# The first row of an attention and expert kernel: a new order of work, weight pieces waited for one by one, two low parts moved to VectorE

## The chip, the cores and the metric

One core of one Trainium2 chip. The metric is the device time of one execution in microseconds, the median of several runs.

## What is computed

For each of 16 rows (batch entries) of 1024 tokens by 256 features, in float32: the row is normalised, and to the row itself are added a causal attention (one head of 256) and a layer of 16 experts, of which four are chosen for each token:

```python
xn = _layernorm(x, axis=-1)
q, k, v = xn @ Wq, xn @ Wk, xn @ Wv
scores = jnp.einsum('bqe,bke->bqk', q, k) / jnp.sqrt(256)
weights = jax.nn.softmax(jnp.where(causal, scores, -jnp.inf), axis=-1)
attention = jnp.einsum('bqk,bke->bqe', weights, v)
sel_probs = jax.nn.sigmoid(jnp.einsum('btd,ed->bte', xn, expert_sel))
_, sel_index = jax.lax.top_k(sel_probs, 4)      # values normalised to sum 1
scores_all = jax.nn.relu(jnp.einsum('btd,edh->bteh', xn, keys))
values_all = jnp.einsum('bteh,ehv->btev', scores_all, values)
out = x + attention + (chosen values_all * gate).sum(experts)
```

## The kernel before

Every matrix product is made of three: each operand is split in a high part, rounded by ScalarE, and a low part, source less high part, and TensorE adds high by high, high by low and low by high. So each operand, weights included, passes ScalarE (rounding) and then VectorE or GpSimd (subtraction) before TensorE may read it.

The order of the work is written out by hand. `FRONT` and `FIRST` (from L44) hold row 0, `ROW` holds rows 1 to 14 and `LAST` row 15; each is a string of tokens, `WORK` is their sequence, and every engine walks through it and does the steps that are its own, in that order. So a step that waits on an engine holds all later steps of that engine. The tokens that matter here, with the row's number left out:

- T: turning of two normalised tiles by TensorE into `xt`; N: normalising by VectorE; X: product of the query and key weights into one matrix; XS: its scaling and rounding.
- V, Q: value and query products. F: forming of raw sums for the Strassen-like expert products (three 128x512 VectorE instructions, L801 to L803); FH, FL: their high and low parts.
- C0 to C3: choice of the experts on VectorE (L913 to L931). G: turning of the gates by TensorE (L1033), then a copy by VectorE; GW: the gates are written to DRAM by SyncE, GS: a spread of them back to all partitions, two DMAs for each unit.
- B0 to B8: rounding of nine weight pieces by ScalarE, of which 0 to 6 are up-weight factors (`FACTORS` is 7) and 7 and 8 the down weights in two halves (`PIECES` is 9). The raw halves lie in `hid` and `kept`, the raw up weights in `xres`, the raw weight sums in `prob` and `gates`, each of which is used for something else later.
- S: scores (and VectorE's row maximum), E: exponential, I and Z: division by the row sum, TP: VectorE's turning in squares, PW and PR: the round trip of the turned squares through DRAM on SyncE's queue, PH and PL: high and low part of what came back, A: attention product.
- P01 to P37: expert products (group, number), W, O, K: ScalarE's keeping of sums, Y, J: VectorE's additions, U: gating on VectorE (L869), H and L: high and low part of a unit (low parts of odd units on GpSimd, L579), D: down product (L1138).
- M+: statistics of the next row, XL: its load, XR: a residual load, R and RS: residual sum and store.

In row 0 some things are done before the sequence. SyncE issues all input loads, then waits until the fifth low part is done and loads four residual pieces, writes the gates, waits for all seven factor low parts and issues the spreads of units 0 to 3. GpSimd does low parts and weight sums in one block: that of the value weights, that of the query-key matrix, four weight sums (L572), then nine low parts (L560). The first expert product P01 waits until all nine are done:

```python
pool.wait_ge(up_in, 16)
pool.wait_ge(a_full, DC)
...
for n in range(PIECES):
    experts_low(n)
...
if r == 0 and g == 0:
    pe.wait_ge(experts_lo, PIECES)
```

PSUM banks are given out by `assign_banks` from the sequence: a ring of four banks in `FRONT`, then three; a step that takes a bank waits until its last user is through.

## Time and profile before

| | us |
|---|---|
| median of 3 runs | 1346.44 (1344.71 to 1348.46) |
| the profiled execution | 1339.3 |
| its span | 1337.3 |

| engine | busy us | share |
|---|---|---|
| TensorE | 1300.1 | 97% |
| TensorE weight loads | 1196.1 | 89% |
| VectorE | 1162.6 | 87% |
| ScalarE | 701.5 | 52% |
| GpSimd | 237.3 | 18% |

The page comes from one profiled execution. An engine's busy time is the union of its instructions; the lists of waits say what released an engine after idle time. The granted clock is a share of TensorE's full speed, 1.00 for 2.4 GHz and 0.50 for 1.2 GHz. Row 0 fills the first 100 us or so of the span; its end overlaps with the beginning of row 1.

### The profile page before, as it was taken

What the parts mean: (1) busy time and instruction counts of PE and PEld (TensorE: products, weight loads), DVE (VectorE), ACT (ScalarE), POOL (GpSimd) and SP (SyncE); (2) the same over time, 40 slices, a digit from 0 to 9 for tenths busy, and PEclk for the clock granted to TensorE, in tenths of its full rate; (3) what the DMA queues carried; (4) which work ended last, traced back from release to release, by engine and by line L of the source; (5) the groups of instructions that cost most, each with busy time, mean ns of one, the idle gap of its engine ahead of it and who ended that gap; (6) DMA issues with size and microseconds to landing.
All of it is one profiled execution on the core that took longest, in us unless ns stands there. A gap on an engine that the chain in (4) does not pass through costs nothing.

```text
span 1337.3 us, 24636 instructions
## 1 busy us (share of the span) xinstructions
PE 1300.1 (97%) x8491; PEld 1196.1 (89%) x8491; DVE 1162.6 (87%) x2594; ACT 701.5 (52%) x1424; POOL 237.3 (18%) x179
## 2 busy tenths in 40 slices
PE   5799999999999999999999999999999999999998
PEld 4698998989989899998989989899898999989998
DVE  7898998989989898898989989899898988989765
ACT  4464554645546455554645645455464555546453
POOL 5311211111120121211112111111211211111011
PEclk8899999999999999999999999999999999999999
DMA  3465646556565666655566466664656666566545
GB/s 129 149 188 164 189 138 194 165 181 192 147 191 153 185 184 188 185 160 175 164 196 191 141 186 181 178 190 149 193 151 186 184 188 184 159 181 176 151 142 155
DMA packets 199676, 230.14 MB, mean 172 GB/s; under 512 B 48256, under 2 KB 148608, under 8 KB 199552
## 3 DMA queue, kind: packets, MB, share of 16 engines
q1 hardware_dynamic: 161744, 180.33, 46.7%
q10 hardware_dynamic: 37808, 48.24, 11.2%
q8 instruction: 68, 1.11, 0.4%
q14 instruction: 56, 0.46, 0.1%
HBM read 157.17 MB, written 71.30 MB: 171 GB/s over the span
## 4 chain that ended last, share of the span: by engine, by line
PE 77%; DMA 9%; SPq 6%; DVE 5%; ACT 1%; issue 1%; POOL 0%; ACTq 0%; DVEq 0%
PE ps_acc L1140 8%; PE ps_acc L1142 8%; PE ps_acc L1138 8%; PE ps L993 7%; PE ps L995 7%; PE ps L994 7%; PE ps L1117 7%; PE ps L1118 6%; PE ps L1119 6%; DMA prob<-square_scratch 5%; PE ps_acc L1074 4%; SPq L463 4%; PE ps_acc L1075 4%; PE ps_acc L1076 4%; SPq L497 2%; DMA gate_scratch<-plus_space 1%
## 5 line engine op out<-in xcount | busy, mean ns | idle before, releaser
L579 POOL TENSOR_TENSOR h_lo<-hid,h_hi 128x512 fp32r<-128x512 f32 x128 | 181.6, 1419 | 966.7 <-ACT h_hi L593 966.7
L1142 PE MATMUL ps_acc<-dn_hi,h_lo 128*128 128x256 f32 x1024 | 289.5, 283 | 0.0
L1140 PE MATMUL ps_acc<-dn_lo,h_hi 128*128 128x256 f32 x1024 | 289.4, 283 | 0.0
L1138 PE MATMUL ps_acc<-dn_hi,h_hi 128*128 128x256 f32 x1024 | 289.1, 282 | 0.2 <-DVE h_lo L875 0.2
L593 ACT ACTIVATE h_hi<-hid 128x512 fp32r<-128x512 f32 x256 | 160.6, 628 | 137.3 <-DVE hid L869 74.5
L1138 PEld LDWEIGHTS ps_acc<-dn_hi,h_hi 128*128 128x128 f32 x1024 | 195.2, 191 | 8.1 <-DVE h_lo L875 0.8
L1140 PEld LDWEIGHTS ps_acc<-dn_lo,h_hi 128*128 128x128 f32 x1024 | 195.5, 191 | 6.2
L1142 PEld LDWEIGHTS ps_acc<-dn_hi,h_lo 128*128 128x128 f32 x1024 | 195.5, 191 | 0.0
L1074 PE MATMUL ps_acc<-v_hi,pt_hi 128*128 128x256 f32 x576 | 163.8, 284 | 8.2 <-DVE pt_lo L849 8.2
L1076 PE MATMUL ps_acc<-v_hi,pt_lo 128*128 128x256 f32 x576 | 162.6, 282 | 0.0
L1075 PE MATMUL ps_acc<-v_lo,pt_hi 128*128 128x256 f32 x576 | 162.6, 282 | 0.0
L634 ACT ACTIVATE prob<-ps,neg_max 128x128 f32<-128x128 f32 (+7 forms) x128 | 94.6, 739 | 78.2 <-DVE neg_max L898 48.7
L993 PE MATMUL ps<-xt_hi,q_hi 128*128 128x512 f32 (+4 forms) x384 | 131.2, 342 | 0.0
L994 PE MATMUL ps<-xt_lo,q_hi 128*128 128x512 f32 (+4 forms) x384 | 131.1, 341 | 0.0
L995 PE MATMUL ps<-xt_hi,q_lo 128*128 128x512 f32 (+4 forms) x384 | 131.0, 341 | 0.0
L849 DVE TENSOR_TENSOR pt_lo<-prob,pt_hi 128x128 fp32r<-128x128 f32 (+7 forms) x128 | 99.1, 775 | 30.6 <-ACT pt_hi L593 28.4
L869 DVE SCALAR_TENSOR_TENSOR hid<-ps,gates 128x512 f32<-128x512 f32 x128 | 87.9, 686 | 42.5 <-PE ps L1119 41.9
L1074 PEld LDWEIGHTS ps_acc<-v_hi,pt_hi 128*128 128x128 f32 x576 | 109.7, 190 | 16.7 <-DVE pt_lo L849 13.6
L593 ACT ACTIVATE pt_hi<-prob 128x128 fp32r<-128x128 f32 (+7 forms) x128 | 87.1, 680 | 66.6 <-DMA prob<-square_scratch 44.9
L641 ACT ACTIVATE prob<-prob,row_inv 128x128 f32<-128x128 f32 (+7 forms) x128 | 99.0, 774 | 37.9 <-DVE row_inv L890 37.9
L845 DVE STREAM_TRANSPOSE prob<-prob 128x128 f32<-128x128 f32 (+7 forms) x128 | 99.0, 773 | 20.5 <-ACT prob L641 17.8
L869 DVE SCALAR_TENSOR_TENSOR hid<-hid,gates 128x512 f32<-128x512 f32 x128 | 115.6, 903 | 0.8 <-DMA gates<-gate_scratch 0.5
(125 smaller groups left out, 3101.9 us busy)
## 6 DMA issues: line engine op xcount, KB each, us to landing
gates<-gate_scratch SPq DMA_DIRECT2D x512, 128.0 KB, 3.4
out<-xres ACTq DMA_DIRECT2D x64, 256.0 KB, 4.2
xp<-in_xs ACTq DMA_DIRECT2D x15, 1024.0 KB, 4.8
square_scratch<-xp SPq DMA_DIRECT2D x120, 128.0 KB, 2.3
xp<-square_scratch SPq DMA_DIRECT2D x30, 512.0 KB, 5.3
xres<-in_x ACTq DMA_DIRECT2D x60, 256.0 KB, 3.2
square_scratch<-prob SPq DMA_DIRECT2D x64, 128.0 KB, 3.3
prob<-square_scratch SPq DMA_DIRECT2D x16, 512.0 KB, 5.5
```

The lines of the kernel that those rows point to most:

```text
L579: nc.gpsimd.tensor_tensor(h_lo[:, 1], hid[:, 1], h_hi[:, 1].bitcast(F32), ALU.subtract).then_inc(h_low_odd, 1)
L593: return nc.scalar.activation(to, of, ACT.Copy)
L869: nc.vector.scalar_tensor_tensor(out=hid[:, u % 2], in0=(chain, sums, hid[:, 0], hid[:, 1])[n], scalar=0.0, in1=gates[:, n], op0=ALU.max, ...
L993: nc.tensor.matmul(out_ap, s_hi, m_hi, start=(m == 0), stop=False)
L994: nc.tensor.matmul(out_ap, s_hi, m_lo, start=False, stop=False)
L995: ins = nc.tensor.matmul(out_ap, s_lo, m_hi, start=False, stop=(m == n - 1))
L1074: nc.tensor.matmul(to, hi, v_h, start=opens and kt == 0, stop=False, skip_group_check=True)
L1075: nc.tensor.matmul(to, hi, v_l, start=False, stop=False, skip_group_check=True)
L1076: ins = nc.tensor.matmul(to, lo, v_h, start=False, stop=closes and kt == i, skip_group_check=True)
L1138: nc.tensor.matmul(to, hi, dn_hi[:, hc], start=opens and t == 0, stop=False, skip_group_check=True)
L1140: nc.tensor.matmul(to, hi, dn_lo[:, hc], start=False, stop=False, skip_group_check=True)
L1142: ins = nc.tensor.matmul(to, lo, dn_hi[:, hc], start=False, stop=closes, skip_group_check=True)
```

## The change

Only row 0 is touched.

- `FRONT` and `FIRST` are in a new order. Among much else: normalising pair 3 stands ahead of T0's low part and pair 2 ahead of T1's, X0 stands between T0 and T1, V0 comes first, P01 and S0 come before G, Q2 after P06, P02 and S1; PH0 stands before H1 where it stood behind it; S3 stands before P05.
- GpSimd does the first two weight sums before the query-key low part, and no low parts of the down weights. These are done by VectorE, in new steps BL7 and BL8. `hid` may be written by the first gating after BL7, `kept` by the first keeping after BL8, and the first down products wait for them.
- Each of the first group's products waits for its own weight piece and those before it.
- SyncE does nothing ahead of the sequence beyond the input loads: writing of the gates and the first spreads are steps of it (GW, GS0 to GS3), and residual loads of row 0 are steps of ScalarE's queue (XR0 to XR3).

```diff
...
 FRONT = """
-T0 T1 N3 N2 X0 X1 XS V1 V3 T3 T2 V2 V0 F B0 B1 V7 V6 B2 V5 V4 C0 C1 B3 C2 FH2 C3 B4 B5 Q3 B6 B7 Q1 Q0 G B8 FL2
+N3 T0 N2 X0 T1 X1 T3 XS T2 V0 V1 V7 F V4 B7 V6 V5 FH2 FL2 V3 V2 C0 C1 B0 B1 Q0 B2 Q1 B3 Q3 C2
 """
 FIRST = """
-Q2 FH1 FH3 FL1 FH4 FL3 FL4 S0 S1 XL+ E0 I0 P01 P02 Z0 P06 W0 TP0 E1 U0 S2 I1 P05 H0 O0 P07 L0 Y0 Z1 TP1 P03 PW0 U1
-U2 H1 S3 PR0 P04 PW1 PH0 L1 J0 M+04 D0 P11 H2 U3 PL0 K1 GS4 PR1 L2 D1 P16 D2 E2 H3 N+1 I2 N+0 Z2 GS5 P12 L3 A0 TP2
...
+B4 P01 C3 B5 FH1 S0 FH3 G FL1 B6 FL3 GW GS0 FH4 E0 P06 FL4 B8 XL+ P02 I0 GS1 Z0 S1 GS2 TP0 E1 BL7 I1 Q2 Z1 BL8 W0 S2
+U0 S3 TP1 PW0 H0 P05 O0 P07 L0 PR0 P03 Y0 PH0 U1 H1 GS3 U2 PL0 E2 D0 PW1 XR3 L1 H2 A0 P04 M+04 PR1 J0 I2 L2 U3 Z2
+TP2 D1 N+0 GS4 PH1 H3 PL1 N+1 P11 D2 TV+0 K1 XR1 P12 P16 PW2 L3 U4 XR0 E3 D3 GS5 W1 P15 A1 O1 M+48 GS6 P13 U5 P17
...
 """
 ROW = """
 M+04 P01 S0 K0 P06 W0 E0 P02 U0 PR-7 H0 S1 P05 I0 O0 N+0 Z0 TP0 L0 Q3 P03 P07 Y0 U1 D0 PH-7 H1 XR1 PL-7 E1 U2 L1 S2
...
         rest = token[len(kind):]
         at = r + rest.count("+") - rest.count("-")
         number = rest.lstrip("+-")
-        if kind in ("X", "B"):
+        if kind in ("X", "B", "BL"):
             work.append((kind, int(number)))
         elif kind == "XS":
             work.append((kind,))
...
         w_lo = sem("w_lo")
         experts_hi = sem("experts_hi")
         experts_lo = sem("experts_lo")
+        values_hi = sem("values_hi")
+        values_lo = sem("values_lo")
         stats_done = sem("stats_done")
         aggr_done = sem("aggr_done")
         var_ready = sem("var_ready")
...
             def load_ahead(n, tiles, into):
                 sp.dma_start(xp[:, tiles], one_row(rows, n)[:, tiles]).then_inc(into, 16)
-            def load_residual(n, k):
-                pair = slice(2 * k, 2 * k + 2)
-                sp.dma_start(xres[:, pair], one_row(rows, n)[:, pair]).then_inc(xres_in[k], 16)
-
             def spread_gates(r, u):
                 g, n = u // 4, u % 4
...
             def next_gates(r, u):
-                sp.wait_ge(h_ready, NU * r + u - 3)
+                if r == 0 and u < 4:
+                    sp.wait_ge(w_lo, 2)
+                    sp.wait_ge(experts_lo, FACTORS)
+                else:
+                    sp.wait_ge(h_ready, NU * r + u - 3)
                 spread_gates(r, u)
             def write_gates(r):
...
                 sp.wait_ge(p_left[i % 2], 16 * BANDS * (HALF * r + i // 2 + 1))
                 squares_back(prob[:, i % 2, 0:(i + 1) * P], i + 1, i % 2, p_back[i % 2])
-            sp.wait_ge(experts_lo, 5)
-            for k in range(NBLK):
-                load_residual(0, k)
-            write_gates(0)
-            sp.wait_ge(w_lo, 2)
-            sp.wait_ge(experts_lo, FACTORS)
-            for u in range(4):
-                spread_gates(0, u)
             for step in WORK:
                 kind = step[0]
                 if kind == "GW":
...
             inverse_deviation(0, 0)
             weight_low(1, flat(wv_lo), wvs_raw, flat(wv_hi))
             inverse_deviation(0, 1)
-            weight_low(2, flat(a_lo), a_raw, flat(a_hi))
             pool.wait_ge(up_in, 16)
-            pool.wait_ge(a_full, DC)
             for n, (to, a, b, op) in enumerate(up_sums):
                 if n > 1:
                     pool.wait_ge(weight_sums, n)
+                if n == 2:
+                    weight_low(2, flat(a_lo), a_raw, flat(a_hi))
+                    pool.wait_ge(a_full, DC)
                 nc.gpsimd.tensor_tensor(to, a, b, op).then_inc(weight_sums, 1)
-            for n in range(PIECES):
+            for n in range(FACTORS):
                 experts_low(n)
             def odd_unit_low(r, u):
...
                 _, hi, src = piece(n)
                 if n >= FACTORS:
                     act.wait_ge(dn_in[n - FACTORS], 16)
-                elif n in (2, 3, 4):
+                    copy(hi, src).then_inc(values_hi, 1)
+                    return
+                if n in (2, 3, 4):
                     act.wait_ge(up_in, 16)
                 else:
                     act.wait_ge(weight_sums, {0: 1, 1: 2, 5: 3, 6: 4}[n])
...
             def keep_sum(r, g):
                 act.wait_ge(products, product_done(r, g, 6))
+                if r == 0 and g == 0:
+                    act.wait_ge(values_lo, 2)
                 if r or g:
                     act.wait_ge(sum21, GROUPS * r + g)
                 copy(kept[:, 0], sums).then_inc(sum_kept, 1)
...
             def next_residual(r, k):
-                wait_apart(act, stored[k], 16 * r, passed)
+                if r:
+                    wait_apart(act, stored[k], 16 * r, passed)
+                else:
+                    act.wait_ge(experts_lo, 5)
                 pair = slice(2 * k, 2 * k + 2)
                 act.dma_start(xres[:, pair], one_row(rows, r)[:, pair]).then_inc(xres_in[k], 16)
...
                 dve.wait_ge(ring_full, job_done(*job))
                 nc.vector.tensor_copy(gate_t[:], bank_of(job)[:, 0:P]).then_inc(ring_free, 1)
+            def values_low(n):
+                lo, hi, src = piece(n)
+                dve.wait_ge(values_hi, n - FACTORS + 1)
+                nc.vector.tensor_tensor(lo, src, hi.bitcast(F32), ALU.subtract).then_inc(values_lo, 1)
+
             def gated(r, u):
                 g, n = u // 4, u % 4
...
                     dve.wait_ge(sum22, GROUPS * r + g + 1)
                 else:
                     dve.wait_ge(sum21, GROUPS * r + g + 1)
+                if r == 0 and u == 0:
+                    dve.wait_ge(values_lo, 1)
                 dve.wait_ge(gates_in[n], 32 * (GROUPS * r + g + 1))
                 nc.vector.scalar_tensor_tensor(
                     out=hid[:, u % 2], in0=(chain, sums, hid[:, 0], hid[:, 1])[n], scalar=0.0, in1=gates[:, n],
...
                     choose(*step[1:])
                 elif kind == "G":
                     take_gates(step)
+                elif kind == "BL":
+                    values_low(step[1])
                 elif kind == "F":
                     form_sums(step[1])
                 elif kind == "FL":
...
                     if g == 0:
                         pe.wait_ge(sum_lo, LOW_NUMBER["FL", r, m])
                 to, opens = (chain if n in (1, 2, 4, 7) else sums), n in (1, 7)
+                if r == 0 and g == 0:
+                    pe.wait_ge(experts_lo, left + 1)
                 if n == 1:
                     bank_free(("P", r, g, n))
                     if g == 0:
                         turned(pe, ring_free, xt_low, r, range(2))
-                    if r == 0 and g == 0:
-                        pe.wait_ge(experts_lo, PIECES)
                 elif n == 2:
                     if r or g:
                         pe.wait_ge(seeded, GROUPS * r + g)
...
                 g, n = u // 4, u % 4
                 hc, half, piece = g + (4 * (n // 2)), HALF_OF[n], ("D", r, u)
+                if r == 0 and u < 4:
+                    pe.wait_ge(values_lo, u // 2 + 1)
                 pe.wait_ge(h_low_odd if u % 2 else h_low, (NU * r + u) // 2 + 1)
                 for b in range(2):
                     k = 2 * half + b
```

## Rows read from the trace of the kernel before

**Rows 1.** The page, part 1: engine, busy us (share of the span), instructions
```profile
PE 1300.1 (97%) x8491; PEld 1196.1 (89%) x8491; DVE 1162.6 (87%) x2594; ACT 701.5 (52%) x1424; POOL 237.3 (18%) x179
```

**Rows 2.** Busy time by stretch: length, each engine's busy us (instructions), granted clock, DMA share, GB/s
```profile
0.00:100.00 100.00, 78.77 (x444) 68.91 (x445) 83.06 (x190) 50.44 (x109) 35.54 (x29) 0.93 0.50 155
```

**Rows 3.** TensorE's waits, first 120 us: total us, times, longest us
```profile
PE ps L1018 <- DVE xp L773: 10.4, 2, 9.5
PE ps_acc L1033 <- DVE logit_space L931: 4.8, 1, 4.8
PE ps L993 <- DVE v_lo L791: 3.4, 1, 3.4
```

**Rows 4.** Busy time by stretch, four single microseconds, for the granted clock (PEclk)
```profile
26.00:27.00 1.00, 0.13 (x1) 0.13 (x1) 1.00 (x3) 0.48 (x1) 1.00 (x1) 0.57 0.00 0
32.00:33.00 1.00, 1.00 (x4) 0.73 (x4) 0.97 (x13) 0.60 (x1) 1.00 (x2) 0.52 0.23 76
36.00:37.00 1.00, 0.00 (x0) 0.00 (x0) 0.70 (x3) 0.00 (x0) 1.00 (x2) 0.69 0.07 24
43.00:44.00 1.00, 1.00 (x8) 0.98 (x8) 1.00 (x3) 1.00 (x3) 0.00 (x0) 0.90 0.17 55
```

**Rows 5.** TensorE in order of time: start us, length us, line, operation
```profile
33.46 0.40 PE L994 MATMUL ps_acc<-xt_lo,a_hi 128*128 128x512 f32 x1
33.69 0.39 PE L995 MATMUL ps_acc<-xt_hi,a_lo 128*128 128x512 f32 x1
38.88 0.45 PE L1033 MATMUL ps_acc<-ident,logit_space 128*128 128x128 f32 x1 [4.80 <-DVE logit_space L931]
...
57.56 0.39 PE L1138 MATMUL ps_acc<-dn_hi,h_hi 128*128 128x256 f32 x1 [0.16 <-DVE h_lo L875]
```

**Rows 6.** GpSimd in order of time
```profile
18.66 2.56 POOL L572 TENSOR_TENSOR prob<-xres 128x512 f32<-128x512 f32 x2
27.58 3.77 POOL L560 TENSOR_TENSOR up_lo<-xres,up_hi 128x512 fp32r<-128x512 f32 x3
36.15 2.33 POOL L560 TENSOR_TENSOR dn_lo<-kept,dn_hi 128x1024 fp32r<-128x1024 f32 x1
```

**Rows 7.** VectorE in order of time
```profile
21.47 1.67 DVE L801 TENSOR_TENSOR xp<-xp 128x512 f32<-128x512 f32 x1
27.73 1.21 DVE L913 TENSOR_SCALAR plus_space<-logit_space 128x128 f32<-128x128 f32 x1
34.56 1.65 DVE L929 TENSOR_SCALAR gate_max<-gate_sum 128x8 f32<-128x8 f32 x1
47.02 0.65 DVE L869 SCALAR_TENSOR_TENSOR hid<-ps,gates 128x512 f32<-128x512 f32 x1
```

**Rows 8.** Line L802 after 100 us: durations min/median/max in ns
```profile
L802 DVE TENSOR_TENSOR xp<-xp x14: 678/679/680, 173.1 to 1229.2; 128x512 f32<-128x512 f32 x14
```

**Rows 9.** Issues of the first 60 us (KB each, us to landing), and VectorE's timeline
```profile
xres<-in_keys SPq DMA_DIRECT2D x1, 1024.0 KB, 7.8
...
58.33 1.70 DVE L773 TENSOR_SCALAR xp<-xp,meanvar,rstd 128x256 f32<-128x256 f32 x2
```

**Rows 10.** Groups by line and form: total busy us, mean ns, idle before
```profile
L849 DVE TENSOR_TENSOR pt_lo<-prob,pt_hi 128x1024 fp32r<-128x1024 f32 x16 | 19.6, 1225 | 19.5 <-ACT pt_hi L593 19.5
```

**Rows 11.** SyncE's queue in order of time
```profile
42.38 5.09 SPq L463 DMA_DIRECT2D gates<-gate_scratch  x8
47.52 2.01 SPq L497 DMA_DIRECT2D square_scratch<-prob  x4
53.05 0.34 SPq L501 DMA_DIRECT2D prob<-square_scratch  x1
```

**Rows 12.** ScalarE in order of time, with the idle time before and its releaser
```profile
51.14 0.63 ACT L593 ACTIVATE h_hi<-hid 128x512 fp32r<-128x512 f32 x1 [1.66 <-DVE hid L869]
54.83 0.31 ACT L593 ACTIVATE pt_hi<-prob 128x128 fp32r<-128x128 f32 x1 [3.06 <-DMA prob<-square_scratch]
```

**Rows 13.** Busy time by stretch, the end of the first row's work
```profile
80.00:110.00 30.00, 29.98 (x201) 27.55 (x200) 28.23 (x68) 16.92 (x39) 3.98 (x3) 1.00 0.45 133
```

13 lines of the change are left out of this document (6 added, 7 removed).

## Prediction

> **What bounds the kernel now.** I read the page first: TensorE is busy 97% of the span [rows 1]. Then the stretches: of the 37.2 us in which TensorE is idle (1337.3 less 1300.1), 21.2 lie in the first 100 us [rows 2], so from about 80 us on the kernel is bound by TensorE, and whatever TensorE gains or loses in the first 80 us stays to the end. Then TensorE's waits in the first 120 us [rows 3]: beside the lead-in (9.5 us up to the first transpose, which the change leaves alone) there are two large ones, 3.4 us before the first query product Q, and 4.8 us before the turning of the gates G, where VectorE's choice of experts ends last. Then the clock [rows 4]: it falls from full (2.4 GHz) to half (1.2 GHz) at the end of each of these two waits and comes back at 33.0 and 43.2. TensorE issues a 512-wide matmul every 0.23 us at full clock [rows 5], twice that at half. So 26.9 to 33.0 and 38.9 to 43.2 run at half speed and lose 3.0 and 2.1 us against full speed. All that the change could win is thus 21.2 - 9.5 + 5.1 = 16.8 us, or 1.2% of the time; later rows issue the same instructions in the same order.
>
> The waits have one cause behind them. GpSimd computes without a break from 18.7 to 38.5 (sums of the expert weights, seven low parts of the up weights at 1.26 us, two of the down weights at 2.3) [rows 6], and the VectorE instructions that lie beside it take turns with it. The first forming of sums F takes 1.67 us [rows 7] where the same kind later takes 0.68 [rows 8]; choice C0's addition takes 1.21, and inside choice C3 the clamp of only eight numbers takes 1.65 [rows 7]. A VectorE instruction of this kind waits for GpSimd's current one and then runs.
>
> The Trainium skill, page "SBUF — State Buffer", section "Who interferes with whom", states this as an exclusive lock, held for the whole instruction, between GpSimd and a VectorE instruction with two SBUF inputs or in a two-port mode. The rows agree. By this rule a 1024-wide GpSimd instruction costs the waiting VectorE instruction up to 2.3 us and a 512-wide up to 1.3, so that dropping the two wide ones saves the choice up to 1.0 us for each collision.
>
> **The change, part by part.** Sums are against the profiled execution (span 1337.3, time 1339.3); the median of the runs, 1346.4, is 7.1 higher, and I carry that offset over unchanged.
>
> *Front (to 26 us).* X0 comes before T1, and normalising pairs 3 and 2 come forward. GpSimd's first two weight sums no longer wait for the query-key low part but for the keys, which land 7.8 us after their issue at 4.83 [rows 9], at 12.6. They run 12.6 to 15.2, beside normalising pair 2, which at 13.7 meets them. Such a pair took 1.70 us beside GpSimd [rows 9] and its two instructions may each lose a turn: pair 2 ends between 14.4 (no collision) and 15.9 (one turn each); I take 15.9, since F shows strict turns. TensorE idles 1.2 us from 14.7. T3, T2 and the V products follow, ScalarE now being behind (T3, query-key scaling, T2, four V copies in turn). V7's low part ends at 22.0, F starts there, about 0.6 us later than before (21.47 [rows 7]). But GpSimd has nothing after its fourth sum (23.1) until B0, which ScalarE reaches at 26.8. So F is one collision (22.0 to 23.7) and two instructions at 0.6: it ends at 24.9 instead of 26.4. V4's low part at 25.3 frees the bank of V2; Q0 starts at 26.1, against 26.9, with waits of 1.0 and 1.2 us behind it in place of 3.4. I expect full clock: Q0, Q1, Q3 (18 matmuls x 0.23) end at 30.2 instead of 33.9 (the last was issued at 33.69 [rows 5]).
>
> *Choice and G.* Before, VectorE went from C0's start at 27.7 [rows 7] to G's start at 38.9 [rows 5] with nothing in between, 11.2 us. Now C0 starts at 27.3, three low parts of Q (0.63 each, as [rows 8] has for a subtraction of this width, 1.9) stand inside the chain, and GpSimd's seven low parts run from 27.4, when B0 is done, to 36.4 or 36.8. Against 11.2 + 1.9 I take off 1.0 for C0's addition, which comes just ahead of the first low part, and 2.0 in C3: its last product now meets one short turn at most where it met the second wide one, and its first subtraction and the clamp meet 1.3 us turns instead of 2.3. That is 27.3 + 11.2 + 1.9 - 3.0 = 37.4; with a collision at C0 37.9. G starts at 37.4 instead of 38.9, in bounds of 36.4 (no collision in C3) and 39.5 (two turns of 1.3 more, less what they share). A wait for each weight piece lets P01 (0.23 x 6) and S0 (0.7) go first, at 31.3; before, the first product waited for all nine pieces, but it stood behind G, Q2, S0 and S1 and these pieces were ready at 38.5 [rows 6], before G, so the wait by itself held nothing up. They fill 2.1 us of TensorE. It then idles 3.9 us, and I expect the clock to fall again for 4 to 6 us (loss 2.1 to 3.0). The queue behind G is P06, P02, S1, Q2: all TensorE work waits behind this in-order step, as before.
>
> *Down weights.* GpSimd loses 4.7 us at its end [rows 6]. VectorE gains two 1024-wide subtractions; the nearest row, 1024-wide pt_lo, gives 1.22 us each [rows 10], 2.4 us together, or up to 2.5 each if each met a 1.3 us GpSimd step, which sets the upper end at 5.0. By then GpSimd is idle, so I take 2.4. They sit before gated unit U0, and keeping the sum (W0), on which P05 waits, waits for the second. VectorE after C3: S0 0.65, G copy 0.3, three low sums 1.9, S1 (which comes at 41.8 because of the half clock), transpose, BL7 (to 44.1), Q2's low part, BL8 (to 46.2), S2, U0 at 47.0. Before, U0 started at 47.02 [rows 7]. So VectorE's 1.5 us lead is paid back by the two subtractions. P05 starts at 46.9 (before 47.5). TensorE has S3 (1.4 us) done beyond what it had before, a lead of about 2 us here.
>
> *SyncE's queue.* Four residual loads leave it for ScalarE's queue, each 0.4 us of ScalarE there, one of them (XR3) ahead of rounding H2; this costs at most 0.4 and was nothing for SyncE, which issued them in idle time. Gates are written at 38.7; the three first spreads (1.27 each) end at 44.3 instead of eight DMAs from 42.4 to 47.5 [rows 11]. Then PW0 (2.0), and PR0, which came 3.5 us after PW0's last issue [rows 11]: 49.8 here, landed 51.6. The fourth spread moves behind PR0, issued at 50, for U3 at 55: hidden.
>
> *What is late next.* In the new order rounding PH0 stands before H1 on ScalarE; before it stood behind [rows 12]. H1 thus waits for the round trip: 51.9 to 52.5 (before 51.1 to 51.8), and L1 on GpSimd, J0 and P11 follow: D1 54.2 to 55.6, P11 to 56.3, D2 (twelve matmuls, 0.12 each) to 57.8, with P16 (0.7) still to do and A0 (0.4) done ahead; before, D2 started at 57.6 [rows 5] and ended at 59.0. Net lead: 0.9 to 1.4 us. The rest of the row has 1.6 us idle in TensorE and I leave it as it is.
>
> The sum is the same thing counted otherwise: idle plus clock loss, beyond the lead-in, was 11.7 + 5.1 = 16.8; it becomes 1.2 + 1.0 + 1.2 + 1.1 + 3.9 to the turning of G, 3.0 in small waits to 57, 1.6 later and 2.5 clock loss, 15.5. Gain 1.3 us: profiled time 1338.0, median 1345.1.
>
> **Rivals.** *A, the clock holds.* If the choice ends toward 36.4, or the clock does not fall in the wait for G, P06 to Q2 run at full speed. S1 then comes 1.3 us earlier, the subtractions with it, and 2.5 us of clock loss go. For it: one of the two idle stretches is gone and the other is shorter (3.9 against 4.8). Against it: the clock fell already within a wait of 3.4 us [rows 3, 4]. Gain 1.3 + 2.5 = 3.8, with no small waits lost 5.5: 1341 to 1342.6. The Trainium skill, page "TensorE: Matmul & The Clock Gate", section "What's actually happening", says that the point of transition varies from run to run by where it falls; no run here shows that yet, and by it rival A could hold in one execution and not in the next.
>
> *B, the round trip blocks ScalarE (slower).* Before, PH0 started at 54.83 after 3.1 us of waiting [rows 12]. If the round trip keeps its old time, because the next row's 1 MB load is now issued at 41 and shares the engines with it, H1 goes from 51.1 to 55.1, L1 ends at 57.4, D1 at 58.9, P11 at 59.6 and D2 at 61.1, 2.4 us later than before by the same count: median 1348.8. It turns from gain to loss once the tile lands after about 52.9. For it: the order of the two steps is plain in the text. Against: SyncE reaches PW0 3 us earlier.
>
> *C, VectorE takes it back.* From 80 to 110 VectorE is busy 28.2 of 30 us [rows 13], so it can take in only 1.8 us more of lead; a TensorE that is ahead by more waits there. It caps A at about 1.8 us of gain and leaves the forecast as it is: 1344.6 to 1346.4. That the change does nothing to the end at all is the upper end of this.
>
> **How the numbers follow.** Forecast with C: 0.60 (gain 0 to 3). A: 0.23. B: 0.17. The likeliest gives 1345.1. Two in ten may lie outside: low 1340.8 (all of A), high 1348.8 (B's own time). About 0.3%, 4 us, is what can be told from no change. Faster by more: most of A's upper half and a little of the forecast, 0.20. Slower by more: B with a still later landing, 0.08. Within: 0.72.
>
> **What would show it.** In the new trace: G's wait about 3.9 us and its start near 37.4; no half clock from 26 to 33, half clock from 37 to about 42; F in about 2.9 us; each down subtraction 1.2 us on VectorE near 43 and 45; gates out near 38.7; H1 released by PH0's DMA near 52. I am wrong if G starts below 36 or above 39.5, if the clock stays full, or if TensorE idles more than 2 us between 57 and 110.

## The result, and the profile after

| | before | after |
|---|---|---|
| median of the runs, us | 1345.2 (6 runs, 1344.0 to 1348.5) | 1337.0 (6 runs, 1335.4 to 1340.9) |
| the profiled execution, its span | 1339.3, 1337.3 | 1336.1, 1334.2 |

After over before is 0.9940, 95% interval 0.9922 to 0.9958: 8.2 us faster, where 1.3 were forecast with 1340.8 as the lower end. The two profiled executions differ by 3.2 us only. That of before was an unusually fast one: of 30 later runs of before on one chip only two took as little (median 1343.7, 1335.4 to 1349.2). So the base of the forecast was one execution from the fast end, and the 7.1 us that it carried over as an offset were not an offset but spread; for the changed kernel the same difference, median less profiled execution, is 0.9 us.

The page of after, part 1 (engine, busy us, share, instructions), and busy time by stretch (length, busy us of TensorE, its weight loads, VectorE, ScalarE, GpSimd, granted clock, DMA share, GB/s):

```profile
PE 1298.0 (97%) x8491; PEld 1192.9 (89%) x8491; DVE 1162.0 (87%) x2596; ACT 700.2 (52%) x1424; POOL 230.6 (17%) x177
```

```profile
0.00:100.00 100.00, 78.96 (x466) 68.58 (x467) 82.69 (x198) 52.26 (x118) 29.52 (x27) 0.98 0.50 148
```

TensorE's busy time falls by 2.1 us against [rows 1] and its idle time in the first 100 us hardly moves, 21.2 to 21.0 [rows 2]. What moves is the clock and when things are done. TensorE's waits in the first 120 us (total us, times, longest):

```profile
PE ps L1029 <- DVE xp L775: 9.4, 1, 9.4
PE ps L1044 <- DVE logit_space L940: 3.2, 2, 3.0
PE ps L1128 <- ACT ps L588: 1.9, 2, 1.5
PE ps_acc L1029 <- DVE xp L775: 1.7, 1, 1.7
...
PE ps L1128 <- POOL up_lo L554: 0.8, 1, 0.8
```

These answer [rows 3]: the wait of 3.4 us before the first query product is gone, that before the gates (L1044 now) is 3.0 instead of 4.8, and three are new: 1.7 us before the turning of T3 (L1029 into `ps_acc`), 0.8 before P01's weight piece, and 1.5 at 56.4 us, where P12 waits for ScalarE's step K1. K1 stands on ScalarE behind rounding PH1, and PH1 waited 2.3 us for the second round trip. The granted clock around the gates, third column from the right:

```profile
36.00:38.00 2.00, 2.00 (x8) 1.59 (x7) 2.00 (x5) 1.41 (x3) 0.00 (x0) 0.63 0.13 39
38.00:40.00 2.00, 2.00 (x9) 1.81 (x9) 0.79 (x5) 0.40 (x1) 0.00 (x0) 0.52 0.41 53
40.00:42.00 2.00, 2.00 (x11) 1.52 (x9) 1.77 (x5) 1.51 (x4) 0.00 (x0) 1.00 1.01 406
```

One half-clock stretch is left in this column, from 36.5 to 40.1; [rows 4] had two, over 10 us together. The column reads 1.00 from the start on, but the durations of the first products do not bear it out. The products X in before, eight in one go, and in after, four and four:

```profile
12.45 3.60 PE L1150 MATMUL ps<-gates 128*128 128x256 f32 x8
```

```profile
10.35 1.91 PE L1163 MATMUL ps<-gates 128*128 128x256 f32 x4
12.77 1.03 PE L1163 MATMUL ps<-gates 128*128 128x256 f32 x4
```

The first four in after, and all eight in before, run at about half the rate of the last four in after. By such durations TensorE came to its full rate at about 12 us in after and 16 in before, and at about 14 and 17.6 in the second traces of the two below. The new order, with X0 ahead of T1, keeps TensorE busy from 9.4 to 13.8 us, where before it idles 0.9 us ahead of T1. Neither the prediction nor an experiment took this stretch apart, so its share of the gain is open.

VectorE in order of time, as in [rows 7] (start us, length us; L803 and L804 are the first two of the three that form the sums F, L922 is choice C0, L938 the clamp and L940 the last product of C3, L862 the two new subtractions, L878 the first gating):

```profile
20.94 0.68 DVE L803 TENSOR_TENSOR xp<-xp 128x512 f32<-128x512 f32 x1
21.54 1.79 DVE L804 TENSOR_TENSOR xp<-xp 128x512 f32<-128x512 f32 x1
...
26.21 0.22 DVE L922 TENSOR_SCALAR plus_space<-logit_space 128x128 f32<-128x128 f32 x1
...
33.46 0.56 DVE L938 TENSOR_SCALAR gate_max<-gate_sum 128x8 f32<-128x8 f32 x1
34.53 0.93 DVE L940 SCALAR_TENSOR_TENSOR logit_space<-plus_space,route_sb,gate_inv 128x128 f32<-128x128 f32 x1 [0.16 <-DVE gate_inv L939]
...
40.19 1.18 DVE L862 TENSOR_TENSOR dn_lo<-hid,dn_hi 128x1024 fp32r<-128x1024 f32 x1
...
42.29 1.22 DVE L862 TENSOR_TENSOR dn_lo<-kept,dn_hi 128x1024 fp32r<-128x1024 f32 x1
...
44.31 0.69 DVE L878 SCALAR_TENSOR_TENSOR hid<-ps,gates 128x512 f32<-128x512 f32 x1
```

GpSimd, as in [rows 6]: seven low parts, and nothing behind them.

```profile
26.44 2.54 POOL L554 TENSOR_TENSOR up_lo<-prob,up_hi 128x512 fp32r<-128x512 f32 x2 [3.66 <-ACT up_hi L588]
28.94 3.79 POOL L554 TENSOR_TENSOR up_lo<-xres,up_hi 128x512 fp32r<-128x512 f32 x3
32.68 2.54 POOL L554 TENSOR_TENSOR up_lo<-gates,up_hi 128x512 fp32r<-128x512 f32 x2
```

SyncE's queue, as in [rows 11], and ScalarE's rounding PH0 and H1, as in [rows 12]:

```profile
36.26 0.34 SPq L475 DMA_DIRECT2D gate_scratch<-plus_space  x1
39.46 3.70 SPq L461 DMA_DIRECT2D gates<-gate_scratch  x6
43.20 2.01 SPq L499 DMA_DIRECT2D square_scratch<-prob  x4
47.02 0.34 SPq L503 DMA_DIRECT2D prob<-square_scratch  x1
```

```profile
48.83 0.31 ACT L588 ACTIVATE pt_hi<-prob 128x128 fp32r<-128x128 f32 x1 [2.67 <-DMA prob<-square_scratch]
49.04 0.61 ACT L588 ACTIVATE h_hi<-hid 128x512 fp32r<-128x512 f32 x1
```

The gates turn at 35.6 instead of 38.9, are written at 36.3 instead of 40.7, the first round trip goes out at 43.2 instead of 47.5, its way back is issued at 47.0 instead of 53.1, and PH0 starts at 48.8 instead of 54.8. The gates of row 1 turn at 110.7 instead of 114.8 in these two executions.

What held the way back: PR0 may be issued once PW0's four writes have landed. That took 1.8 us after the last of them here and 3.5 in before. Ahead of them stands the load of the next row, 1 MB, on ScalarE's queue: at 38.1 here, 5.1 us before PW0, and at 45.1 in before, 2.4 us before it. The same goes through all twenty traces of this case: where the load was issued 5 us or more before PW0 (seven traces) the way back went out 1.3 to 2.0 us after the last write, and where it was issued 1.8 to 4.4 us before (twelve traces) 3.0 to 4.7. (In the twentieth, e_front, four more loads stood behind it: 3.1.) No run moved the load alone, so this is read, not shown by an edit.

### The profile page after: what moved, and what is told of

Read it like the earlier page. It is cut to its first block, busy times and chain, and to the rows that moved or that the text cites. A ratio compares the mean times of both kernels' runs of the same rounds, so it can differ in the third digit from the quotient of the medians.

```text
span 1334.2 us, 24645 instructions
## 1 busy us (share of the span) xinstructions
PE 1298.0 (97%) x8491; PEld 1192.9 (89%) x8491; DVE 1162.0 (87%) x2596; ACT 700.2 (52%) x1424; POOL 230.6 (17%) x177
## 3 DMA queue, kind: packets, MB, share of 16 engines
q1 hardware_dynamic: 160656, 179.28, 46.9%
## 4 chain that ended last, share of the span: by engine, by line
PE 77%; DMA 10%; SPq 6%; DVE 4%; issue 1%; ACT 1%; POOL 0%; DVEq 0%; ACTq 0%
PE ps_acc L1153 8%; PE ps_acc L1155 8%; PE ps_acc L1151 8%; PE ps L1004 7%; PE ps L1006 7%; PE ps L1005 7%; PE ps L1128 6%; PE ps L1129 6%; PE ps L1130 6%; PE ps_acc L1085 5%; DMA prob<-square_scratch 4%; PE ps_acc L1086 4%; PE ps_acc L1087 4%; SPq L461 4%; DMA square_scratch<-prob 3%; SPq L499 2%
## 5 line engine op out<-in xcount | busy, mean ns | idle before, releaser
L878 DVE SCALAR_TENSOR_TENSOR hid<-ps,gates 128x512 f32<-128x512 f32 x128 | 87.9, 687 | 41.3 <-PE ps L1130 40.9
L636 ACT ACTIVATE prob<-prob,row_inv 128x128 f32<-128x128 f32 (+7 forms) x128 | 99.1, 774 | 38.1 <-DVE row_inv L899 38.0
L588 ACT ACTIVATE kept<-ps 128x512 f32<-128x512 f32 x128 | 76.1, 595 | 77.3 <-PE ps L1130 74.8
```

Source lines behind the costliest of these rows:

```text
L588: return nc.scalar.activation(to, of, ACT.Copy)
```

## The experiments

Times are medians of up to twelve runs, each with its ratio to the kernel before, run on the same chip at the same time. "Gates of row 1" is the start of their turning in the one profiled execution, a measure of what row 0 is worth. A long execution lies up to 8 us to either side of the median, so that intervals are 0.12 to 0.24% (1.5 to 3 us) to each side. The part behind the gates of row 1 spreads as much as row 0: in the traces of the long kernels (span less the start of that turning) it took 1219.0 to 1227.6 us, and 1222.5 and 1224.9 in the two of before against 1223.5 and 1222.8 in the two of after.

| kernel | ratio (95%) | gates of row 0 | first gating | gates of row 1 |
|---|---|---|---|---|
| before, first trace | 1 | 38.9 | 47.0 | 114.8 |
| c_before, again | 0.9992 (0.9978 to 1.0007) | 39.0 | 47.1 | 116.9 |
| after, first trace | 0.9940 (0.9922 to 0.9958) | 35.6 | 44.3 | 110.7 |
| c_after, again | 0.9934 (0.9912 to 0.9957) | 36.5 | 45.2 | 110.6 |
| e_pool | 0.9966 (0.9948 to 0.9984) | 37.0 | 46.5 | 113.8 |
| e_allwait | 0.9968 (0.9952 to 0.9985) | 39.8 | 48.9 | 114.2 |
| e_spread | 0.9964 (0.9940 to 0.9987) | 36.8 | 45.7 | 113.3 |
| e_vlow | 0.9965 (0.9952 to 0.9978) | 36.0 | 45.0 | 112.9 |
| e_front | 1.0006 (0.9993 to 1.0019) | 36.5 | 48.9 | 117.0 |
| e_first | 0.9951 (0.9933 to 0.9969) | 34.6 | 46.0 | 111.5 |
| g_warm | 0.9971 (0.9960 to 0.9983) | 39.4 | 46.9 | 117.3 |
| a_warm | 0.9946 (0.9930 to 0.9963) | 37.1 | 46.2 | 111.2 |
| a_pool | 0.9926 (0.9904 to 0.9948) | 34.5 | 43.3 | 109.0 |

**Both kernels again.** No edit.

> The kernel before, unchanged, run again as a control. Theory one (the gain in row 0 is the 3 to 4 us that the two traces show, and the rest of the 8.2 us between the medians is that the profiled execution of before, at 1339.3, lay 6 us under its own median): ratio to the kernel before within 0.2% of 1, its runs spread over 1339 to 1348, and a second trace has single waits in later rows that the first has not, 3 to 6 us of them. Rival (the change removes some 5 us that no trace of before shows): its runs all lie at 1344 or above and the new trace differs from the first in row 0.

> The changed kernel, unchanged, run again beside the others so that each of them has both kernels on its own chip. Theory one: 0.994 within 0.002, its trace again turning the gates of row 0 at 35.6 within 0.5 us and those of row 1 near 110.7. Rival: the ratio comes out nearer to 0.997, what the two traces alone give.

Measured: 1342.8 (0.9992) and 1334.7 (0.9934). The second trace of before has a span of 1341.8 and turns the gates of row 1 at 116.9, 2.1 us later than the first. The single waits of 3 to 6 us in later rows that I expected are not there: behind the gates of row 1 TensorE idled 16.0 us against 15.8 in the first. Its waits in row 0:

```profile
PE ps_acc L1033 <- DVE logit_space L931: 6.0, 1, 6.0
PE ps L993 <- DVE v_lo L791: 2.7, 1, 2.7
```

The wait before the gates is 6.0 us here and 4.8 in the first trace, though the gates come at the same time: before the query products the clock fell 1.7 us later (at 27.9 for 26.1), these ended earlier, and the time was simply waited. Behind the gates it came back 1.7 us later too, at 44.9 for 43.2, which costs 0.9 us of work there. So the same program has 2 us of spread in row 0 alone, and the pair c_before and c_after shows 6.4 us at the gates of row 1 where the first pair shows 4.1. My rival that 0.997 would come out is outside the interval.

**Down weights back on GpSimd** (e_pool), one part undone:

```diff
             for n in range(FACTORS):
                 experts_low(n)
+            for n in range(FACTORS, PIECES):
+                lo, hi, src = piece(n)
+                pool.wait_ge(values_hi, n - FACTORS + 1)
+                nc.gpsimd.tensor_tensor(lo, src, hi.bitcast(F32), ALU.subtract).then_inc(values_lo, 1)
...
-                elif kind == "BL":
-                    values_low(step[1])
```

> The changed kernel with one part undone: the down weights' low parts are again done by GpSimd, after its seven others. Theory one (the move to VectorE is worth little because GpSimd is idle after 35.2 and VectorE is the engine that is short before the first gating): GpSimd does them from 35.2 to 40, three 512-wide subtractions of VectorE meet them and lose 1 to 3 us in turns, the keeping of the sum may start at 40 instead of 43.5, and the time is within 1.5 us of the changed kernel, rather below. Rival (the move is what brought the gain): 3 us or more slower than the changed kernel.

Measured: 1337.9, on the same chip 3.2 us above c_after by the medians and 4.3 by the ratios (0.4 to 8 with both intervals); gates of row 1 3.3 us later. VectorE's three low parts of the sums (L816), and GpSimd's two wide subtractions beside them:

```profile
37.67 5.26 DVE L816 TENSOR_TENSOR ts_lo<-xp,ts_hi 128x512 fp32r<-128x512 f32 x3
```

```profile
36.55 2.42 POOL L573 TENSOR_TENSOR dn_lo<-hid,dn_hi 128x1024 fp32r<-128x1024 f32 x1
38.93 2.85 POOL L573 TENSOR_TENSOR dn_lo<-kept,dn_hi 128x1024 fp32r<-128x1024 f32 x1
```

The three take 5.3 us where the changed kernel has 1.9, beside two GpSimd instructions of 2.4 and 2.9. But the first gating comes only 1.4 us later than in c_after. What follows behind it is the load of the next row, which waits for these low parts, in e_pool and in c_after:

```profile
42.96 0.44 ACTq L711 DMA_DIRECT2D xp<-in_xs  x1
```

```profile
38.93 0.43 ACTq L707 DMA_DIRECT2D xp<-in_xs  x1
```

In e_pool it is issued 1.8 us before PW0 (44.7) instead of 5.5, PW0's writes land 4.1 us after their last issue instead of 1.5, and PH0 starts at 53.1 instead of 49.8: 3.3 us, which is what is missing at the gates of row 1. So in row 0 the move is worth about 3 us, by way of the turns and the late load. Both are read from rows that lie side by side; no run took the turns away and kept the work. For the whole time 3 to 4 us is the best value with a wide interval, and the traced execution of e_pool, the fastest of its twelve, made row 0's loss good behind it (1219.0 us behind the gates of row 1). "Rather below" was wrong: I had seen the collisions and priced them at 1 to 3 us but thought them hidden.

**All seven pieces waited for** (e_allwait):

```diff
                 if r == 0 and g == 0:
-                    pe.wait_ge(experts_lo, left + 1)
+                    pe.wait_ge(experts_lo, FACTORS)
```

> The changed kernel with one part undone: every product of the first group waits until all seven factors have their low parts, not for its own piece. Theory one: the first product and the first scores, at 30.3 to 32.6 in the changed kernel, wait to 35.2 and push the turning of the gates behind them, to 37.3 at full clock or 39.5 at half; TensorE is idle 5.7 us in one piece; 2 to 4 us slower than the changed kernel. Rival (nothing, since VectorE's choice ends at 35.5 anyway and the work of 2.3 us only changes its place): within 1 us.

Measured: 1340.4, 5.7 us above c_after by the medians and 4.6 by the ratios (0.8 to 8.3 with both intervals), gates of row 1 3.6 us later. TensorE's wait for the weight pieces:

```profile
PE ps L1128 <- POOL up_lo L554: 5.8, 1, 5.8
```

P01 stands ahead of the gates in the new order, so its wait holds them: 39.8 instead of 36.5, near the 39.5 expected; the best value of the cost lies above the 2 to 4 us that I had put on it. In this order the wait for each piece is needed; in the old one P01 stood behind the gates, and all pieces were ready before them.

**Only the down weights moved** (e_vlow): before, with the low parts on VectorE.

```diff
-            for n in range(PIECES):
+            for n in range(FACTORS):
                 experts_low(n)
...
-... Z0 P06 W0 TP0
+... Z0 P06 BL7 BL8 W0 TP0
```

> One part alone: the kernel before, its order unchanged, with the two low parts of the down weights moved from GpSimd to VectorE (ahead of the first keeping of a sum). Theory one (GpSimd's wide subtractions, 33.8 to 38.5 in before, are what stretched choice C3 and held the turning of the gates): GpSimd ends at 33.8, C3 at 35 to 36, the gates turn at 35.5 to 36.5 instead of 38.9; 2.4 us of VectorE's work come back ahead of the first gating; 1 to 3 us faster than before. Rival (the choice's own chain sets the end, the collisions only fill its gaps): the gates turn within 1 us of 38.9 and the kernel is 1 to 3 us slower for VectorE's extra work.

Measured: 1338.7, 0.9965, 4.4 us below before by the medians and 4.7 by the ratios, more than the 1 to 3 expected. VectorE's clamp (L943) and last product of the choice (L945), the two subtractions (L867), the first gating (L883):

```profile
34.76 0.17 DVE L943 TENSOR_SCALAR gate_max<-gate_sum 128x8 f32<-128x8 f32 x1
35.44 0.45 DVE L945 SCALAR_TENSOR_TENSOR logit_space<-plus_space,route_sb,gate_inv 128x128 f32<-128x128 f32 x1 [0.16 <-DVE gate_inv L944]
...
42.50 1.21 DVE L867 TENSOR_TENSOR dn_lo<-hid,dn_hi 128x1024 fp32r<-128x1024 f32 x1
43.62 1.22 DVE L867 TENSOR_TENSOR dn_lo<-kept,dn_hi 128x1024 fp32r<-128x1024 f32 x1
...
44.99 0.65 DVE L883 SCALAR_TENSOR_TENSOR hid<-ps,gates 128x512 f32<-128x512 f32 x1
```

The clamp takes 0.17 instead of 1.65 [rows 7] and the gates turn at 36.0 instead of 38.9; the first gating comes at 45.0 instead of 47.0, with two subtractions more in front of it. In the choice alone the wide instructions cost 2.9 us.

**New FRONT, old FIRST** (e_front) and **old FRONT, new FIRST** (e_first), each with the rest of the changed code:

```diff
 FIRST = """
+B4 C3 B5 B6 G B8 GW GS0 GS1 GS2 GS3
 Q2 FH1 FH3 FL1 FH4 FL3 FL4 S0 S1 XL+ XR0 XR1 XR2 XR3 E0 I0 P01 P02 Z0 P06 BL7 BL8 W0
```

> The new FRONT with the changed kernel's weight handling, followed by before's FIRST (what FRONT no longer holds, B4, C3, B5, B6, G, B8 and the gates' write and spreads, stands ahead of it; the first product and first scores again behind the gates and Q2). Theory one (the front brings the earlier gates and one half-clock stretch fewer, the new FIRST brings the work that fills the wait for the gates): gates turned near 35.6, TensorE idle 5 to 6 us ahead of them, half clock once; about half of the gain, 3 to 5 us faster than before. Rival (all of it is in the front): as fast as the changed kernel within 1 us.

> The changed kernel's code and new FIRST, with the FRONT of before. Theory now (the down parts on VectorE free the choice of GpSimd's wide turns, which gave 4 to 5 us alone, in old FRONT and old FIRST; the new FRONT alone gave nothing; so the new FIRST carries the other 4 us, the early PW0 and first spreads above all): gates turned near 36, PW0 issued at 43 to 44, 2 to 4 us faster than the old order with the down parts moved, so 7 to 9 us faster than before. Rival (FRONT and FIRST only pay together, since the new FIRST needs the clock that the new FRONT keeps): no faster than the old order with the down parts moved, 3 to 5 us.

Measured: 1342.95 (1.0006), where 3 to 5 us less than before were expected, and 1338.3 (0.9951), 6.2 to 6.6 us less, between its theory and its rival. e_front has nothing left of what e_vlow won. TensorE's longest wait in it behind the lead-in, and two steps of ScalarE's, the four residual loads and the first exponential E0:

```profile
PE ps L1046 <- DVE logit_space L942: 6.0, 1, 6.0
```

```profile
43.19 2.50 ACTq L705 DMA_DIRECT2D xres<-in_x  x4
45.79 0.37 ACT L631 ACTIVATE prob<-ps,neg_max 128x128 f32<-128x128 f32 x1 [4.07 <-issue]
```

The new FRONT works off the three query products at full clock by 30.3, and with the old FIRST nothing is left to do before the gates: TensorE waits 6.0 us and the clock falls. But this is not the whole of its loss. The gates turn at 36.5 against 36.0 in e_vlow and the row maximum for E0 is ready at 43.2 against 41.9; E0 itself starts at 45.8 against 41.9, because this variant has the four residual loads ahead of it on ScalarE's queue (2.5 us), where neither before nor after has them. The first gating follows 3.9 us later than in e_vlow and the gates of row 1 4.1. So 2.5 us of e_front's loss come from the way it was put together, and it doesn't say what the new FRONT is worth. e_first turns the gates at 34.6 after a wait of 1.4, but had the other half-clock stretch, at 26. What is shown is that the new FIRST with the old FRONT has most of the gain; how much FRONT adds to it (0.9951 against 0.9934 to 0.9940) lies within the intervals.

**The clock held** (g_warm on before, a_warm on after):

```diff
+            def hold_clock(times):
+                for _ in range(times):
+                    nc.tensor.matmul(ps_acc[:, 0, 0], wv_hi[:, 0, 0:P], xt_hi[:, 0, 0, 0:D], start=True, stop=True,
+                                     skip_group_check=True)
...
+                if job == FIRST_Q:
+                    hold_clock(28)
+                if job == ("G", 0):
+                    hold_clock(56)
```

This is g_warm; a_warm has the second of the two calls alone, with 22 for 56.

> The kernel before with idle matmuls (256 columns, into a bank that nothing uses yet) in its two waits of row 0, 28 ahead of the first query product and 56 ahead of the gates, so that TensorE's clock need not fall. Their result is not used. Theory one (behind the gates VectorE and the gates' way through DRAM set the pace, the half clock costs little): both half-clock stretches are gone, gates still at 38.9, the first product 2 us earlier, and 0 to 2 us faster at the end. Rival (the half clock is what the change saved): 4 to 5 us faster.

> The changed kernel with 22 such idle matmuls ahead of the gates' turning, in its one wait of 3 us. Theory one: no half clock from 36 to 41, P06 to Q2 end 2 us earlier, VectorE has S1 and Q2 earlier and the first gating moves from 44.3 to about 43.3: 0.5 to 1.5 us faster than the changed kernel. Rival (VectorE has no slack and takes nothing of it): no difference.

Measured: g_warm 1340.1 (0.9971), the gates of row 1 no earlier than in before (117.3); a_warm 1335.9 (0.9946), no better than after. g_warm's first 100 us (third number from the right: granted clock):

```profile
0.00:100.00 100.00, 82.94 (x510) 73.24 (x511) 80.73 (x187) 48.43 (x106) 35.68 (x29) 1.00 0.51 154
```

[rows 2] has 78.77 us busy there; g_warm has 82.94 with the 84 idle products among them, at full clock, and TensorE waits where it used to work at half. So in its trace the clock was not what held row 0. Its time says something else: 3.0 to 3.9 us less than before, clear of the noise and nearer to the rival (4 to 5) than to the theory (0 to 2). a_warm tested less than it was meant to: its clock held around the gates (0.96 from 34 to 48), but fell in other places, 0.91 up to 20 and 0.90 from 48 to 60, 3.0 us lost in these two against 1.8 in after's one stretch, and its first gating came at 46.2, not 43.3, after waiting 1.7 us for the spread gates. What g_warm's 3 to 4 us are is taken up with the cut kernels below.

**Residual loads and the fourth spread back** (e_spread):

```diff
+            sp.wait_ge(experts_lo, 5)
+            for k in range(NBLK):
+                load_residual(0, k)
...
-... Z0 S1 GS2 TP0 ... H1 GS3 U2 ... PW1 XR3 L1
+... Z0 S1 GS2 GS3 TP0 ... H1 U2 ... PW1 L1
```

> The changed kernel with one part undone: the four residual loads are again at the head of SyncE's own queue and the fourth gate spread stands with the other three, ahead of the first round trip. Theory (this part is worth what it moves): PW0 is issued 1.3 us later, PH0 and what waits behind it on ScalarE 1.3 us later; 0.5 to 1.5 us slower than the changed kernel. Rival (no effect: the residual loads cost nobody anything and the fourth spread hides): within 0.5 us in the trace at the gates of row 1.

Measured: 1340.5 (0.9964). Gates of row 1 at 113.3, 2.7 us later than in c_after. SyncE's queue:

```profile
33.98 1.91 SPq L458 DMA_DIRECT2D xres<-in_x  x4
37.50 0.34 SPq L481 DMA_DIRECT2D gate_scratch<-plus_space  x1
41.13 4.98 SPq L467 DMA_DIRECT2D gates<-gate_scratch  x8
46.16 2.01 SPq L505 DMA_DIRECT2D square_scratch<-prob  x4
49.62 0.34 SPq L509 DMA_DIRECT2D prob<-square_scratch  x1
```

The first round trip goes out at 46.2; in c_after at 44.4. 0.4 of these 1.8 us come from earlier steps (gates at 36.8 for 36.5), 1.3 are the spread. That step is as expected. The time, 3.2 to 4.0 us above the changed kernel by the ratios where 0.5 to 1.5 were expected, is uncertain by 4 us and so doesn't show that the part is worth anything; in this trace the clock held at the gates and fell later (0.86 from 48 to 60).

**GpSimd's sums later** (a_pool), an attempt to go beyond the change:

```diff
             pool.wait_ge(up_in, 16)
+            pool.wait_ge(xn_ready, NT)
             for n, (to, a, b, op) in enumerate(up_sums):
```

> The changed kernel with one wait added: GpSimd begins the sums of the weights only when all of row 0 is normalised, so that its first sum doesn't shut VectorE out of pairs 3 and 2. Theory: pairs 3 and 2 take 0.7 us each instead of 1.7 and 0.7, T3 is turned 0.7 us earlier (at 14.8 instead of 15.5), the sums, which wait 3.4 us for the query-key matrix anyway, end no later, and everything to the gates moves up 0.5 to 0.7 us. Rival: ScalarE is the one behind, the 0.7 us are lost before the forming of the sums.

Measured: 1336.4, 0.9926 (0.9904 to 0.9948), the lowest ratio of all, though not apart from the changed kernel's. Normalising of pair 3 in a_pool, and in after:

```profile
12.01 0.74 DVE L776 TENSOR_SCALAR xp<-xp,meanvar,rstd 128x256 f32<-128x256 f32 x2 [0.69 <-POOL rstd L544]
```

```profile
12.15 1.69 DVE L775 TENSOR_SCALAR xp<-xp,meanvar,rstd 128x256 f32<-128x256 f32 x2 [0.69 <-POOL rstd L544]
```

Pair 3 takes 0.74 instead of 1.69 (2.52 in c_after), T3 is turned at 14.4 instead of 15.5 (16.4) and the gates turn at 34.5; those of row 1 at 109.0, 1.5 to 1.7 us ahead of both traces of after. The step is shown, its worth in the time (under 0.15%) is not.

**Cut to three and to eight rows.** The sequence of before, of after and of two variants ends after the third or the eighth row:

```diff
-        elif 0 <= at < NB:
+        elif 0 <= at < ROWS:
...
-    return pieces(ROW if r + 1 < NB else LAST, r)
+    return pieces(ROW if r + 1 < ROWS else LAST, r)
```

> The kernel before cut to rows 0, 1 and 15's order (three of sixteen rows worked, the other thirteen of the output left out), so that what row 0 is worth stands out of the spread of a long execution. About 20 us less than a fifth of the whole: 260 to 275 us. It is the base for the other short ones.

> The changed kernel cut in the same way to three rows. Theory (all of the gain is row 0's): 4 to 6.5 us less than the short kernel before, as the two pairs of long traces have it at the gates of row 1 (4.1 and 6.4). Rival (part of the 8 to 9 us of the medians comes from later rows, which begin in another state): less than 4 us here. Rival (row 0 is worth all 8 to 9 and the traces were odd executions): 8 us or more here.

> The order of before with the down parts on VectorE, cut to three rows. Theory: 2.5 to 4.5 us less than the short kernel before. Rival (the 4.7 us of its long medians were chance): under 1.5 us.

> The kernel before with idle matmuls in its two waits of row 0 (their result is not used), cut to three rows. Theory (behind the gates VectorE and the way through DRAM set the pace): within 1 us of the short kernel before, though the long one measured 3.9 less. Rival (the half clock costs what it seems): 3 to 4 us less.

> The kernel before cut to eight rows (the output of the other eight left out): the base for the next two. About 285 plus five rows of 81 us: 690.

> The changed kernel cut to eight rows. Three rows gave 4.4 us, sixteen gave 8.2 to 9.0. If the later rows add their part bit by bit, about 5.5 to 6.5 us here. If it is one step somewhere early in the middle rows, 8 to 9. If it belongs to the end or to chance, 4.4.

> The kernel before with idle matmuls in its two waits of row 0, cut to eight rows (their result is not used). With three rows it was 0.25 us slower than the base, with sixteen 3 to 4 faster. If any change of the state in which the middle rows begin takes 3 to 4 us off, 1 to 4 us faster here; if the long medians were chance, equal within 1 us.

| rows | before | after | clock held | down weights moved |
|---|---|---|---|---|
| 3 | 285.0 (284.5 to 287.3) | 280.6 (278.8 to 282.7), -4.4 | 285.3, +0.3 | 285.0 (281.7 to 285.5), 0 |
| 8 | 694.4 (692.1 to 696.0) | 686.5 (683.3 to 689.0), -7.9 | 690.2 (688.9 to 691.0), -4.2 | |
| 16 | | -8.2 and -9.0 | -3.0 (by the ratio -3.9) | -4.4 (-4.7) |

The base took 285.0 us, not the 260 to 275 expected. By the medians row 0 and the two behind it are worth 4.4 us and 3.5 more come between the third and the eighth row. But each of these medians stands on four or five runs that lie 3 to 6 us apart, so that the 3.5 us are within the noise of the four together. The traces put more into row 0 itself: the gates of row 1 turn at 116.3 in s_before and 109.8 in s_after, at 117.0 in m_before and 110.4 in m_after. With the long ones that makes leads of 4.1, 6.4, 6.5 and 6.6 us, and behind those gates the three-row kernel after lost 1.2 us against before where the eight-row one won 4.5; and m_after's trace is the fastest of its four runs (683.3 for a median of 686.5). The clock-held kernel has nothing after three rows and 4.2 us after eight, and there the ranges do not touch. In the trace of s_warm, the slowest of its four runs, TensorE, ahead now, waits 4.6 us in one piece for VectorE's addition J0 (L825, behind the round trip on ScalarE and GpSimd's low part), and behind this wait the clock falls after all, 0.84 from 48 to 60 and 0.93 from 60 to 80, 3.3 us lost, about what s_before loses at the gates (0.76 from 34 to 48, 3.4 us). The loss has only moved:

```profile
PE ps L1127 <- DVE hid L825: 4.6, 1, 4.6
48.00:60.00 12.00, 7.43 (x35) 6.40 (x36) 7.18 (x20) 2.63 (x6) 2.35 (x2) 0.84 0.50 140
60.00:80.00 20.00, 20.00 (x127) 18.46 (x127) 17.08 (x39) 10.07 (x20) 5.58 (x5) 0.93 0.60 184
```

In three rows the early gates alone (s_vlow, 36.4 for 39.2) give nothing either: the medians are equal, four of its five runs lie at 284.6 to 285.5, where 2.5 to 4.5 us less were expected and the long kernel had 4.4. Its trace is 1.7 us ahead at the gates of row 1 (114.6) and loses this behind them. Where the middle rows differ is seen in the eight-row traces. TensorE's waits for the low part of returned probabilities behind row 0, before and after:

```profile
PE ps_acc L1075 <- DVE pt_lo L850: 5.5, 5, 2.1
```

```profile
PE ps_acc L1086 <- DVE pt_lo L852: 2.5, 4, 1.2
```

and one stretch of the cut kernel before, in row 1 (third number from the right: granted clock):

```profile
130.00:140.00 10.00, 7.89 (x43) 7.18 (x42) 7.05 (x11) 3.88 (x7) 1.80 (x1) 0.84 0.52 155
```

Behind 120 us TensorE idles 7.8 us in m_before, 5.2 in m_after and 5.9 in m_warm, and m_before alone has a half-clock stretch there (0.84 of 10 us: 1.6 us lost). These waits of 0.3 to 2.1 us come at one place of each row, the fourth tile's attention product, and in this stretch the clock was at 1.00 while TensorE worked up to 134, idled 2.1 of the next 4 us, and ran at half until 140. c_before, e_vlow, e_front, e_allwait and a_pool each show one such stretch in a later row, the first trace of before, both of after, g_warm and e_pool none. So they are a matter of the execution; whether before has more of them is open. One trace of each is no count.

## Why the prediction was wrong

The direction was right. The size was 1.3 for 8.2 us, and the measured time, 1337.0, lies 8.1 us under the forecast 1345.1 and 3.8 under the range. Two steps failed. The larger is the base: the 7.1 us between the profiled execution of before and the median were added to the profiled time of after, where 0.9 were measured. That is 6.2 of the 8.1 us. The other 1.9 are the sum for row 0, 1338.0 forecast and 1336.1 measured, and there the term that was too small is the net lead of 0.9 to 1.4 us at the down product D2. D2 was to end at 57.8 and ended at 54.8, 4.3 us ahead of before, of which the wait for K1 then took 1.5. Counted as the prediction counts, idle time and clock loss beyond the lead-in: 7.5 us to the gates (8.4 forecast), 3.5 to 57 us (3.0), 0.6 behind (1.6), 1.8 of clock (2.5), so 13.4 and a gain of 3.4, where 15.5 and 1.3 were forecast. And the row 0 that it started from was itself a quick one: against the other traces of before the lead at the gates of row 1 is 6.4 to 6.6 us, not 4.1. By its own steps:

- *Base.* The difference was carried as a constant. It was spread, which the range did not hold at all.
- *Front.* The collision at 12 to 14 us fell on pair 3, not on pair 2, and cost 1.0 us, 1.8 in c_after; T3 was turned at 15.5 and 16.4 (forecast 15.9). F started at 20.9 instead of 22.0 and took 2.9 with one collision, as forecast. C0 came at 26.2, forecast 27.3. Right in kind, forecast 1.1 us too late. That TensorE would come to its full rate some 4 us earlier than in before was not foreseen.
- *Choice.* From C0 to the turning of the gates the forecast allowed 10.1 us, and 9.4 were measured: C3's clamp and product took 0.56 and 0.93, against 1.65 [rows 7] and 2.0 in before. The 2.0 us taken off in C3 were too few; e_vlow shows 2.9 for the wide instructions alone. Gates at 35.6 and 36.5, forecast 37.4, below the lower bound in the first trace. The bound was wrong because it took the no-collision case from a C0 that was itself late.
- *Down weights.* "VectorE's 1.5 us lead is paid back by the two subtractions" was wrong in its result: U0 was to start at 47.0 and started at 44.3, and 45.2 in c_after. The cost itself was right. The two took 1.18 and 1.22 us as priced, and from S1's arrival to U0 VectorE needed 5.0 us where 5.2 were forecast. What was wrong came in with S1, at 39.3 instead of 41.8: 1.1 us from the front, 0.7 from the choice, and 0.7 because the clock fell only 0.9 us behind the gates, so that the products up to S1 took less. e_pool prices the alternative, GpSimd doing these parts beside the low sums of the new order, and not something that before had lost.
- *Wait per piece.* "This wait by itself held nothing up" is right of the old order. In the new one it is worth 4 to 6 us (e_allwait), which the text had split off as P01 and S0 filling 2.1 us.
- *SyncE's queue.* Gates were written at 36.3 (forecast 38.7), but the spreads began 3.2 us later, not the 1.7 of before, for a reason that no run shows; so PW0 went out at 43.2 (44.3). PR0 came 1.8 us after PW0's last issue, not the 3.5 read in [rows 11]: 47.0 for 49.8. PH0 at 48.8, forecast 51.6. This 1.7 us is the largest single piece of the lead that the sum lacked. The lag was taken over from an execution in which the 1 MB load went out 2.4 us before the writes; here it went out 5.1 us before them.
- *Late next.* PH0 does stand before H1 and H1 waits for it (48.8 to 49.0, while `hid` was ready at 48.3), as said, but it costs 0.8 us. Rival B did not come: its condition was a load at 41 that shares the engines with the writes, and the load went out at 38.1. The same order cost more one round later: PH1 stands before H3 and K1, and P12 waited 1.5 us for K1. From 40 to 57 TensorE idles 3.5 us (3.0 forecast in small waits), from 57 to 110 only 0.6.
- *Clock.* Half clock once behind the front, 36.5 to 40.1: 1.8 us lost, forecast 2.5. The prediction left open whether the point at which the clock falls moves from run to run, as the Trainium skill has it (page "TensorE: Matmul & The Clock Gate", section "What's actually happening"): the two traces of before show it 1.7 us apart before the same query products, so they agree. The gates came at the same time in both (38.9 and 39.0); row 0 as a whole did not, with 0.9 us of its 2.1 from the later return of the clock. A's mechanism asked for a clock that holds: g_warm's held and its gates of row 1 came no earlier, so its trace has nothing of the 5.1 us that the prediction counted as winnable in the kernel before. Its time, 3 to 4 us lower, is not explained by that, and the clock as one cause of the gain is not excluded.
- *Later rows.* "Later rows issue the same instructions in the same order", so nothing was allowed for them. Whether part of the gain arises there is open: the medians of the cut kernels say 3.5 us, within their noise, and behind the gates of row 1 the two pairs of long traces say 1.0 us lost and 2.1 won.
